# Graph layer and expert layer on one core: the preparation reordered, keys in two parts, the z split on GpSimd, and products of zeros in TensorE's waits

## What was changed

Four things are changed. In the preparation VectorE's test for sorted edges and the search for `start_i` come ahead of all moments of x, the source indices are loaded by ScalarE's queue, and TensorE's crossing rows come ahead of the turning of x and the weights; the centring of W1 moves to GpSimd. The middle and rest parts of z move from ScalarE and VectorE to GpSimd, behind the gathers, and TensorE waits for them only ahead of the first `apply`. The keys are turned in two parts (window group 0, then groups 1 to 4), in banks 5 to 7, and the one-hot rows are ordered so that the first window needs two of its tile's four. A function `filler` adds products of a row of zeros that write to PSUM columns nothing reads afterwards: 10 ahead of the crossing rows, 9 around the first turn of y, 25 and 36 of 184 columns in the layer stage, and 36, 6, 8 and 12 of 512 columns between the routing's products and the first expert block. The loop's `tile` and the expert blocks keep their instructions.

```diff
+            pool.wait_ge(L["small"], 64)
+            pool.wait_ge(gW1_summed, 1)
+            pool.tensor_scalar(mean_w[:, 1:2], mean_w[:, 0:1], -1.0 / D, None, ALU.mult).then_inc(pool_link, 1)
+            pool.wait_ge(pool_link, 1)
+            pool.tensor_scalar(gW1_sb[:], gW1_sb[:], mean_w[:, 1:2], None, ALU.add).then_inc(gW1_centred, 1)
+
             pool.wait_ge(idx_ready, 1)
             pool.wait_ge(kl_stored, 48)
             gather_edges()
+            for g in range(NG):
+                grp = slice(g * G, (g + 1) * G)
+                pool.wait_ge(zhi, g + 1)
+                pool.tensor_tensor(zres[:, grp, :], z[:, grp, :], z3[:, grp, 0, :], ALU.subtract).then_inc(zrest, 1)
+                pool.wait_ge(zrest, g + 1)
+                pool.tensor_copy(z3[:, grp, 1, :], zres[:, grp, :]).then_inc(zmid, 1)
+                pool.wait_ge(zmid, g + 1)
+                pool.tensor_tensor(z3[:, grp, 2, :], zres[:, grp, :], z3[:, grp, 1, :], ALU.subtract).then_inc(zsplit, 1)
...
+            spread(act, edge_i[:, 1, :], src_rows, L["src"])
...
-            def copy_mid(g):
-                act.wait_ge(zrest, g + 1)
-                act.copy(z3[:, g * G:(g + 1) * G, 1, :], zres[:, g * G:(g + 1) * G, :]).then_inc(zmid, 1)
-
-            for g in range(NG + 2):
-                if g < NG:
-                    copy_xT(g)
-                    deviation(g)
-                if 1 <= g <= NG:
-                    scale_z(g - 1)
-                if g >= 2:
-                    copy_mid(g - 2)
+            copy_xT(1)
+            for g in range(NG):
+                if g >= 1 and g + 1 < NG:
+                    copy_xT(g + 1)
+                deviation(g)
+                scale_z(g)
...
-                for i, (w0, w1) in enumerate(((0, 4 * T), (4 * T, NW))):
-                    act.wait_ge(keyT_psum, r * 4 + 2 + i + 1)
-                    act.copy(keyT[:, 1, w0:w1, :], psum[:, 6 + i, 0:w1 - w0].unsqueeze(2).broadcast_to(
-                        [P, w1 - w0, 2])).then_inc(keyT_sb, 1)
+                act.wait_ge(keyT_psum, r * 2 + 2)
+                act.copy(keyT[:, 1, T:NW, :], psum[:, 7, 0:NW - T].unsqueeze(2).broadcast_to(
+                    [P, NW - T, 2])).then_inc(key_lo_sb, 1)
...
+            def filler(bank, n, c0=0, c1=512):
+
+                for _ in range(n):
+                    pe.matmul(psum[:, bank, c0:c1], ones16[0:1, :], zeros16[:, 0:c1 - c0], start=True, stop=True)
+
+            pe.wait_ge(c_more, 4)
+            filler(7, FILL_EDGES)
+            crossing_rows()
+            pe.wait_ge(unsorted_dve, 1)
+            pe.matmul(psum[:, 7, 511:512], ones[0:T, :], inv[:, 2:3], start=True, stop=True).then_inc(unsorted_pe, 1)
+            pe.wait_ge(c_dve, 3)
             turn_x_rows(0)
...
-            crossing_rows()
+            pe.wait_ge(flag_read, 1)
+            pe.wait_ge(gW1_centred, 1)
...
+            last.then_inc(c_pe, 1)
+
             pe.wait_ge(c_act, 4)
             first_layer(0)
             turn_x_rows(1)
...
             first_layer(4)
-            pe.wait_ge(zhi, NG)
+            pe.wait_ge(zhi, NG - 1)
             pe.wait_ge(rounds_ready, 1)
-            pe.wait_ge(c_more, 7)
             for b in range(4):
                 pe.matmul(psum[:, b, :], ones16[0:1, :], zeros16[:], start=True, stop=True).then_inc(applied, 1)
             for s_ in (applied, win_psum):
                 pe.matmul(psum[:, 5, :], ones16[0:1, :], zeros16[:], start=True, stop=True).then_inc(s_, 1)
-            pe.wait_ge(zsplit, NG)
             n_rounds = pe.value_load(rounds_i[0:1, 0:1], min_val=1, max_val=MAX_ROUNDS)
             with pe.Fori(0, n_rounds) as r:
                 pe.wait_ge(got_key, (r + 1) * 16 * NG)
                 for a in range(2):
-                    for g in range(NG):
-                        last = pe.transpose(psum[:, 4 + 2 * a + g // 4, (g % 4) * T:(g % 4 + 1) * T], gath[:, g, :, a],
-                                            ident[0:T, 0:T])
-                        if g >= 3:
-                            last.then_inc(keyT_psum, 1)
-                pe.wait_ge(keyT_sb, (r + 1) * 4)
+                    last = pe.transpose(psum[:, 5, a * T:(a + 1) * T], gath[:, 0, :, a], ident[0:T, 0:T])
+                last.then_inc(keyT_psum, 1)
...
+                for a in range(2):
+                    for g in range(1, NG):
+                        last = pe.transpose(psum[:, 6 + a, (g - 1) * T:g * T], gath[:, g, :, a], ident[0:T, 0:T])
+                last.then_inc(keyT_psum, 1)
+                pe.wait_ge(zhi, NG)
...
                     if c == 0:
-                        pe.wait_ge(onehots, (r * NT + kt + 1) * 4)
+                        pe.wait_ge(onehots, (r * NT + kt) * 4 + 2)
+                    elif c == 1:
+                        pe.wait_ge(onehots, (r * NT + kt) * 4 + 4)
...
                     for c in range(NC):
+                        if kt == 0 and c == 1:
+                            pe.wait_ge(key_hi_sb, r * 3 + 3)
+                            pe.wait_ge(key_lo_sb, r + 1)
                         window(kt, kt, c, kt == 0 and c < 2)
-                        if kt >= 2:
-                            apply(kt - 2, 0, kt - 2, c)
+                        if kt == 2:
+                            if c == 0:
+                                pe.wait_ge(zsplit, NG)
+                            apply(0, 0, 0, c)
...
+                    if t >= 2 and g < NG - 1:
+                        filler(3, 3, P + NT * NX, 512)
                     for k in range(KD):
                         last = pe.transpose(psum[:, TURN[i % len(TURN)], k * T:(k + 1) * T], tok[:, i, k * P:(k + 1) * P], ident[0:T, 0:T])
                     last.then_inc(tokT_psum, 1)
...
+            filler(7, 4)
             turn_y(0)
+            filler(7, 2)
             second_layer(0)
+            filler(7, 3)
...
+                if k == 0:
+                    pe.wait_ge(bias_sb, 1)
+                if k < NG:
+                    filler(3, 5, P + NT * NX, 512)
                 if 0 <= k - 1 < NG:
                     turn_tokens(k - 1)
...
             pe.matmul(psum[:, 6, 0:2 * NB], ones16[0:1, :], zeros16[:, 0:2 * NB], start=True, stop=True)
+            filler(7, 36)
             for k in range(2):
+                filler(7, 6 * k)
                 pe.wait_ge(pair_oh, k + 1)
...
+            filler(7, 8)
             pe.wait_ge(L["experts"], 48)
             pe.wait_ge(slots_ready, 1)
+            filler(7, 12)
...
-            dve.wait_ge(L["small"], 64)
-            done(dve.tensor_reduce(mean_w[:, 0:1], gW1_sb[:], AX.X, ALU.add))
-            settle()
-            done(dve.tensor_scalar(mean_w[:, 1:2], mean_w[:, 0:1], -1.0 / D, None, ALU.mult))
-            settle()
-            dve.tensor_scalar(gW1_sb[:], gW1_sb[:], mean_w[:, 1:2], None, ALU.add).then_inc(gW1_centred, 1)
+            done(dve.tensor_tensor(junk[0:T, 0:EC - 1], dst16[:, 0:EC - 1], dst16[:, 1:EC], ALU.is_gt))
+            dve.wait_ge(L["nextrow"], 16)
+            done(dve.tensor_scalar(next_f[0:T - 1, :], next_i[0:T - 1, :], -float(HALF_RANGE), None, ALU.add))
+            settle()
+            done(dve.tensor_reduce(inv[:, 0:1], junk[0:T, 0:EC - 1], AX.X, ALU.add))
+            done(dve.tensor_tensor(inv[0:T - 1, 1:2], dst16[0:T - 1, EC - 1:EC], next_f[0:T - 1, :], ALU.is_gt))
+            settle()
+            dve.tensor_tensor(inv[:, 2:3], inv[:, 0:1], inv[:, 1:2], ALU.add).then_inc(unsorted_dve, 1)
...
-            moments(0)
+            dve.wait_ge(L["small"], 64)
+            dve.tensor_reduce(mean_w[:, 0:1], gW1_sb[:], AX.X, ALU.add).then_inc(gW1_summed, 1)
+            dve.wait_ge(unsorted_pe, 1)
+            dve.tensor_scalar(flag[:, 0:1], psum[:, 7, 511:512], 1.0, None, ALU.min).then_inc(flag_read, 1)
+            dve.wait_ge(flag_read, 1)
+            done(dve.tensor_scalar(flag[:, 1:2], flag[:, 0:1], -1.0, 1.0, ALU.mult, ALU.add))
...
             dve.scalar_tensor_tensor(cnt[:, 2, :], psum[0:T, 0:NG, EC + 1], float(EC), cnt[:, 1, :], ALU.mult, ALU.add).then_inc(rows_used, 1)
-            scales(0)
...
-            moments(1)
...
             dve.tensor_copy(start_i[:], start_f[:, 0:NG]).then_inc(idx_ready, 1)
+            moments(0)
+            moments(1)
+            scales(0)
+
+            dve.wait_ge(start_pe, 1)
+            dve.tensor_reduce(largest_size[:], psum[0:NG, 3, P:P + T], AX.X, ALU.max).then_inc(size_dve, 1)
+            moments(2)
             scales(1)
-            moments(2)
-
-            dve.wait_ge(start_pe, 1)
...
-
-
-            def rest_of_hi(g):
-                grp = slice(g * G, (g + 1) * G)
-                dve.wait_ge(zhi, g + 1)
-                dve.tensor_tensor(zres[:, grp, :], z[:, grp, :], z3[:, grp, 0, :], ALU.subtract).then_inc(zrest, 1)
-
-            def rest_of_mid(g):
-                grp = slice(g * G, (g + 1) * G)
-                dve.wait_ge(zmid, g + 1)
-                dve.tensor_tensor(z3[:, grp, 2, :], zres[:, grp, :], z3[:, grp, 1, :], ALU.subtract).then_inc(zsplit, 1)
-
```

(153 more changed lines are left out.)

6 lines of the change are left out of this document (removed).

## The computation

```python
def reference(x, src, dst, ...):
    def gnn(x, edge_src, edge_dst, w, W1, W2, W3):          # 3125 nodes, D = 256, 53125 edges
        agg = segment_sum(x[edge_dst], edge_src, num_segments=3125)
        y = agg + w * x
        h = relu(einsum('nd,hd->nh', y, W1))                # W1 64 x 256
        h = relu(einsum('nh,gh->ng', h, W2))                # W2 32 x 64
        h = relu(einsum('ng,og->no', h, W3))                # W3 256 x 32
        return h + x
    def ffn(x, gamma, beta, Wr, br, W1, b1, W2, b2):        # 8 experts, 2 chosen, H = 512
        xn = layernorm(x) * gamma + beta
        logits = einsum('bsd,de->bse', xn, Wr) + br
        top_vals, top_idx = top_k(logits, 2)
        w_full = softmax(top_vals) scattered over the 8 experts
        for e in range(8):
            h = gelu(einsum('bsd,dh->bsh', xn, W1[e]) + b1[e])
            y = y + (einsum('bsh,hd->bsd', h, W2[e]) + b2[e]) * w_full[..., e, None]
        return y
    x = x + gnn(layernorm(x), src, dst, ...)
    x = x + ffn(layernorm(x)[None], ...)[0]
    return x
```

## The kernel as it stood

| what | value |
|---|---|
| time, median of 3 runs | 482.33 us (472.21 to 484.59) |
| profiled execution, own time | 475.0 us |
| its span | 473.0 us |
| busy: PE, PEld, DVE, ACT, POOL | 381.5, 345.4, 294.8, 222.5, 135.6 us |
| granted TensorE clock over the span | 0.883 |
| granted clock, 40 to 50 and 50 to 60 us | 0.58, 0.50 |
| granted clock, 60 to 70 us, then 100 to 150 us | 0.89, 1.00 |
| granted clock, 150 to 170, 170 to 180, 180 to 190, 190 to 200, 200 to 210 us | 0.83, 0.91, 0.75, 0.94, 0.84 |
| granted clock, 210 to 250 us, then 250 to 440 us | 0.50, 1.00 |
| PE busy, 220 to 230 us | 0.00 of 10 us |
| POOL busy, 40 to 150 us | 0.00 us |

### One profiled run, no edit

One profiled execution on the slowest core, in us unless ns is written; L12 is line 12 of the kernel. 1 busy time (PEld: TensorE's weight loads), 2 busy tenths in 40 slices (PEclk: granted clock), 3 DMA queues, 4 the chain that ended last, 5 costly groups with the idle time before them and its releaser, 6 DMA issues.

```text
span 473.0 us, 12882 instructions
## 1 busy us (share of the span) xinstructions
PE 381.5 (81%) x4344; PEld 345.4 (73%) x4345; DVE 294.8 (62%) x704; ACT 222.5 (47%) x351; POOL 135.6 (29%) x241
## 2 busy tenths in 40 slices
PE   0895598999998789982339999999999999999300
PEld 0784488999998656762339999999999999999200
DVE  2886997999993563466954445444444444444774
ACT  2475566888886255660024444444444444443000
POOL 3050000000000400000044665665565666653300
PEclk9987589999999887975559999999999999999755
DMA  9520399999999369930012222211221221223999
GB/s 217 138 56 1 48 173 201 208 208 215 220 220 202 83 236 391 354 110 0 0 46 62 73 69 67 75 69 69 75 67 67 73 71 69 75 67 97 242 229 313
DMA packets 112696, 62.15 MB, mean 131 GB/s; under 512 B 86625, under 2 KB 106743, under 8 KB 112544
## 3 DMA queue, kind: packets, MB, share of 16 engines
q1 hardware_dynamic: 101168, 41.80, 36.4%
q0 software_dynamic: 6272, 14.93, 9.8%
q10 hardware_dynamic: 5232, 5.12, 3.5%
HBM read 27.70 MB, written 13.64 MB: 87 GB/s over the span
## 4 chain that ended last, share of the span: by engine, by line
PE 69%; DVE 10%; DMA 7%; ACT 5%; issue 4%; SPq 4%; POOL 0%; ACTq 0%; DVEq 0%; POOLq 0%
PE psum L931 20%; PE psum L942 19%; PE psum L792 8%; PE psum L783 7%; PE psum L850 3%; PE psum L920 2%; DMA w_sb<-pair_rows 2%; PE psum L872 2%; SPq L389 2%; DVE res L1147 2%; DMA b_rows<-in_L_ffn_b_dram 2%; PE psum L723 2%; PE psum L714 1%; SPq L289 1%; DMA pair_rows<-yb,scol 1%
## 5 line engine op out<-in xcount | busy, mean ns | idle before, releaser
L931 PE MATMUL psum<-xgT,w_now 128*128 128x128 f32 x832 | 103.4, 278 | 0.0
L931 PEld LDWEIGHTS psum<-xgT,w_now 128*128 128x128 f32 x832 | 99.0, 195 | 0.3 <-issue 0.3
L942 PE MATMUL psum<-w_sb,hT 128*128 x416 | 98.4, 380 | 0.0
L593 ACT CAST cts<-psum 128x1000 bf16<-128x1000 f32 x100 | 78.3, 814 | 25.5 <-PE psum L783 25.0
L942 PEld LDWEIGHTS psum<-w_sb,hT 128*128 128x128 f32 x416 | 75.1, 190 | 8.3 <-issue 0.3
L681 ACT ACTIVATE hT<-up 128x512 f32<-128x512 f32 x52 | 32.7, 630 | 99.4 <-DVE up L1365 99.4
L792 PE MATMUL psum<-z,at 125*128 (+1 forms) x1800 | 67.8, 194 | 4.4 <-DMA at<-cts 4.4
L670 ACT COPY w_now<-w_sb 128x1024 f32 x52 | 54.4, 1046 | 33.1 <-DVEq L1330 21.9
L792 PEld LDWEIGHTS psum<-z,at 125*128 125x128 bf16 x1800 | 62.4, 98 | 5.5 <-issue 3.0
L1365 DVE TENSOR_TENSOR up<-psum,b1T 128x512 f32<-128x512 f32 x52 | 35.9, 691 | 48.1 <-PE psum L931 48.1
L494 POOL DMA_INDIRECT pair_rows<-yb,scol x52 | 52.0, 1000 | 47.0 <-issue 33.7
(11 more groups left out here) (230 smaller groups left out, 354.5 us busy)
## 6 DMA issues: line engine op xcount, KB each, us to landing
w_sb<-in_L_ffn_W_dram SPq DMA_DIRECT2D x2, 4096.0 KB, 19.6
token_rows<-tok SPq DMA_DIRECT2D x5, 560.0 KB
tok<-pair_rows SPq DMA_DIRECT2D x5, 560.0 KB
w_sb<-pair_rows SPq DMA_DIRECT2D x5, 560.0 KB
out_dram<-res ACTq DMA_DIRECT2D x5, 560.0 KB
res<-in_x_dram ACTq DMA_DIRECT2D x3, 560.0 KB
res<-in_x_dram SPq DMA_DIRECT2D x2, 560.0 KB
b_sb<-in_L_ffn_b_dram SPq DMA_DIRECT2D x1, 1024.0 KB, 22.2
```

The source lines that it names most:

```text
L593: act.copy(cts[:, par, :, d0:d0 + nw * WD].rearrange("p h (b d) -> p b h d", b=nb), psum[:, bank:bank + nb, 0:wb * WC].rearrange("p b (d h ...
L931: last = pe.matmul(psum[:, j % 2, c * P:(c + 1) * P], w1_now[:, j % 2, k, c * P:(c + 1) * P], xgT[:, j % 2, k, :], start=(k == 0), stop=(k ...
L942: last = pe.matmul(psum[:, 4 + j % 2, 0:D], hT[:, j % 2, k, :], w2_sb[:, ds(e, 1), k, :].rearrange("p a h -> p (a h)"), start=(k == 0), st ...
```

## Measured

New time over old: 1.0379, so slower.

The changed kernel takes 491.64 us (median of 4 runs, 490.05 to 501.37) beside 478.23 us for the kernel before (4 runs, 472.21 to 484.59). The ratio is 1.0379, with a 95% interval of 1.0293 to 1.0466: it is slower. The profiled execution of the changed kernel spans 488.1 us, where that of before spanned 473.0 us.

The account below looks back on a forecast made before the run. The prediction took the kernel, where the change acts, as bound by chains of waits and TensorE at half clock. 5 + 4 + 2 = 11 us off a profiled 475.0 gave 464; allowing for a higher median, 466 us, 454 to 478.

Parts of the forecast that it names:

- the step that failed: Layer stage: if zeros keep the clock up, three product groups and smaller pieces hold about 8 us; fillers return 4; 4 counted.
- the 61 short ones: Layer stage: the 61 short fillers stand partly in the chain at about 0.1 us each and give back 4 us.
- a price read at the wrong level: Routing: 36 fillers at 0.26 us each, by the clearing products, fit in TensorE's idle time; VectorE's chain is untouched.
- the first expert product: After the routing: it falls from 3.75 us to about 1.9, with the turn ahead of it 2 us gained.
- The last logits: Layer stage: the last logits take 4.02 us, against an estimated 2.1.
- The preparation: Before the tile loop: without z's split wait, keys-to-first-window shrinks from 7.2 us to about 4; 5 us counted.
- GpSimd's split: Preparation: GpSimd is idle from 40 us and the first apply comes late, so splitting z there costs nothing.
- The way to slower: Whole kernel: clock stays at half, 36 fillers overrun some 5 us, others cost 9, preparation gains nothing; about 490 us; slower 0.04.
- the three terms: Whole kernel: preparation 5 us, layer stage 4 us, first expert product with its turn 2 us; sum 11 us.

## Looking back

### Why the prediction was wrong

The forecast was 466 us (454 to 478) and faster; the kernel took 491.64 us and is slower by 3.8%.

- **Main cause.** The fillers, products of one row of zeros, did not raise TensorE's clock, and they took their time in the chain at the lower level. With every filler left out and the rest of the change kept the kernel took 473.35 us in one set of runs and 473.79 us in another, about 18 us less than with them. With only the layer stage's 70 fillers out it took 481.33 us. By the ratios to the kernel before (1.038 with all fillers, 1.009 without those of the layer stage, 0.997 and 0.986 without any) some 14 us of the loss lie in the layer stage and 6 to 11 us in the routing; the marks of the traces give 13.8 and 7.3 us.
- **The layer stage: the step that failed.** It was forecast that the zeros would keep the clock up, save 8 us there and give back 4. The trace shows the opposite: the mean granted clock of the stage went from 0.80 to 0.68, the stage from 57.1 to 70.9 us. The fillers were 11.2 us of work, 9.7 us of it in the chain: the 61 short ones, priced at 0.1 us each, took 0.10 to 0.19 us there, and the 9 long ones around the first turn of y, which had no price, 2.2 us. The logits' products took 20.9 us in place of 13.9. The low clock of that stage was taken for a want of work on TensorE; one-row products put into its waits did not raise it. With the layer stage's fillers out and the others kept its clock was 0.82 and it took 55.8 us. With fillers of 128 rows of zeros in the same places the clock of the stage was 0.90, the stage took 53.2 us, and the kernel 469.01 us.
- **The routing: a price read at the wrong level.** It was forecast that 36 fillers fit in TensorE's idle time at 0.26 us each, and that 2 us would come back at the first expert product. The price came from four products of the same shape that ran at the full clock (1.03 us for four). In the routing the clock was already at 0.50 before the change, and there they cost 0.427 us each: 15.36 us against the 10.7 us for which TensorE had waited. The stretch to the first expert product grew from 26.7 to 34.0 us, and that product took 3.76 us, no less than before (3.75). The 26 further fillers had no price in the sum: the next 6 took 2.67 us against a wait of 1.74 us, the last 20 took 8.64 us against 6.75. The three overruns, 4.6, 0.9 and 1.9 us, add up to the 7.3 us lost, within 0.1 us.
- **A raised clock was not seen to pay either.** With 128 rows in each filler the layer stage took 53.2 us and the routing's stretch 26.7; without any filler they took 54.2 and 26.9 us, and with only the ten fillers of the preparation 52.4 and 27.0. The kernel's ratio was 0.984 (0.969 to 0.998) with the 128 rows, and 0.997 and 0.986 without any filler, with intervals that overlap. The last logits, counted on to fall from 4.02 to 2.1 us, took 4.02 us with the 128 rows too, and the first expert product 3.10 us in place of the 1.9 of the forecast.
- **It was the one row, not the zeros.** With one row of ones in place of one row of zeros the 36 took 15.36 us again and the kernel 491.70 us; with 128 rows of zeros they took 9.07 us. The Trainium skill, page "TensorE: Matmul & The Clock Gate", section "What's actually happening", has the lower clock as the default and says that "activity releases the throttle". The traces agree for products of 128 rows; for products of one row they do not, and the measurement decides: TensorE stood at 0.50 with its row of the profile busy without a gap for 15.4 us.
- **The preparation: right, but for a small cost.** It was forecast that the end of the wait for z's split and the first window on half of the one-hot rows give 5 us. The first window came 6.2 us sooner, and the loop's end 6.4 us. GpSimd's split ended at 43.0 us and the first product that needs it began at 54.8 us, so that TensorE never waited for it. The forecast gave it no cost at all, and it had a small one: VectorE's first two one-hot builds, for which the first window waits, took 1.28 and 1.59 us beside its end, and 1.03 and 1.00 us in the two traces without fillers, in which it had ended before them. By time, the reordering without fillers is 0.986 of the kernel before (0.979 to 0.993) in one set of runs and 0.997 (0.983 to 1.011) in another.
- **The way to slower was named and priced, and given too little.** The prediction had the clock staying at half, with the routing's fillers overrunning by about 5 us, and came to 490 us, with a chance of 0.04 for any outcome over 2% slower. That its sum lies so near the 491.64 us is in part luck: it gave the preparation no gain (6.4 us measured) and the fillers a loss of 14 us in all (21.1 us measured in the layer stage and the routing). No row of the profile of before showed a one-row product raising the clock; that step was assumed and carried two of the three terms, so it deserved a far larger chance.

What stays open: what decides the clock in the preparation. In the traces of the kernel before, of the changed kernel, of the variant with a row of ones and of the one without the layer stage's fillers the products of z took 2.3 to 2.8 us a group of twenty from the second group on. In the other four traces (128 rows in each filler, the preparation's ten fillers alone, and twice no filler) the first three groups took 4.46 us each, and in the two without any filler the first one-hot build came at 53.8 us in place of 41.1. The preparation's instructions alone do not decide it: they are the same in the changed kernel, in the one without the layer stage's fillers and in the one with the preparation's ten alone, and the second group took 2.51, 2.40 and 4.46 us there. Ten fillers ahead of the products made no difference to the time (471.20 us with them, 473.79 us without). Why one-row products leave the clock down, and why it fell when they stood among the real products of the layer stage, no run shows.

### What to carry to other kernels

Ahead of filling an engine's waits to hold its clock, look in the trace for a stretch in which that very product was seen to raise it; busy time is not that evidence. Price a filler at the clock of the stretch where it will stand, count it in full wherever a wait may end before it does, and place it ahead of the wait that it fills, not behind it. See first what the stretch takes without fillers: here even products that raised the clock showed no gain over it. A change of several parts is forecast by its parts, and a term that hangs on one unproven step is given its own chance.

### What the runs showed of the hardware

- The clock raised by fillers did not last over the wait behind them: with 128 rows in each the 12 behind the routing ran in 2.75 us, and the first expert product, 2.6 us after their end and with two turns of rows between, took 3.10 us in the chain, where the steady one takes 1.79; the clock column has 1.00 up to 245 us and 0.50 from 246 us, within that product.
- The clock column can miss a stretch. In the second trace without any filler, the window of 20 to 30 us (its length, busy us of PE, PEld, DVE, ACT and POOL, clock, DMA share, GB/s) and then the timeline's products of z read

```profile
20.00:30.00 10.00, 10.00 (x49) 8.86 (x49) 5.53 (x29) 4.63 (x11) 7.31 (x7) 1.00 0.25 61
```

```profile
25.83 4.46 PE L727 MATMUL psum<-gW1T,xT 128*125 128x64 f32 x20
```

  The column says 1.00, and the twenty products take 4.46 us where they take 2.40 at the full clock. In the trace with 128 rows in each filler, where the column reads 0.50 from 20 to 40 us, such a group took 4.46 us too; so the durations decide.
- In the changed kernel VectorE's first two one-hot builds took 1.28 and 1.59 us while GpSimd split the last group of z beside them, and the last step of that split took 1.45 us. In the two traces without any filler the split had ended 0.2 us ahead of the first build: the same builds took 1.03 and 1.00 us and the same step 0.79 us. Side by side, both engines were slower.
